# Writing out the chunk loops of the two edge stages of a graph network kernel

## The chip, the cores and the metric

The kernel runs on one core of one Trainium2 chip. A core has a tensor engine (TensorE, PE in the rows; its weight loads stand apart as PEld), a vector engine (VectorE, DVE), a scalar engine (ScalarE, ACT), GpSimd (POOL), and SyncE (SP), which here only issues transfers. Each engine runs its own instruction stream; they meet at semaphores. The metric is the device time of one execution in microseconds (us). The kernel before took 3975.16, 3982.38 and 3998.96 us in three runs; the median is 3982.38.

## The reference, cut to what matters

Two layers, each a graph attention stage and a mixture of experts, over 6250 nodes of 256 features and 106250 edges sorted by destination. The change touches the edge part of the attention alone. For layer 1 (8 heads of 32; layer 0 has 4 heads of 64 and multiplies the weights by `dist`):

```python
ft = (feat @ W).reshape(n, H, D)
a1 = jnp.einsum('nhd,hd->nh', ft, attn_l)
a2 = jnp.einsum('nhd,hd->nh', ft, attn_r)
e = jax.nn.leaky_relu(a1[src] + a2[dst], negative_slope=ALPHA)
m = jax.ops.segment_max(e, dst, num_segments=n)
ex = jnp.exp(e - m[dst])
s = jax.ops.segment_sum(ex, dst, num_segments=n)
alpha = ex / s[dst]
msg = ft[src] * alpha[:, :, None]
out = jax.ops.segment_sum(msg, dst, num_segments=n)
```

## The kernel before, in words

The program runs stage after stage with a barrier between: `begin` builds a table in HBM with one row per node (features and source scores), `edges(0)` does the edge part of layer 0, `nodes` and the expert stages follow, `table` builds the second layer's rows, `edges(1)` does its edge part, and `nodes` and the last experts end the program. In the rows the tiles of the two edge stages begin with e0 and e1; the text calls the stages so.

The edges lie in 832 tiles (TILES) of 128, in 52 chunks (CHUNKS) of 16 tiles (CH). Buffers of a chunk are in a ring of 4 (RING). For each chunk:

- POOL (`gather`, lines 846 to 864) waits until VectorE has finished the chunk that used the slot four chunks ago (semaphore `chunk_done`), copies the chunk's 16 columns of source indices from the table `srcE` on the chip into a ring `idx` (L851), waits for that copy, and issues 16 indirect DMAs (L855). Each brings the 128 source rows of one tile into `g`.
- SP (`load`, from L870) reads the 16 first destinations into registers, waits until the slot is free (L880), and issues the transfers of the penalties, relative positions and destination scores: 25 per chunk in e0, 33 in e1.
- ScalarE, TensorE and VectorE compute the scores of the following chunks between the tiles of the present one, at places of a table written by hand (SCHEDULE). The first step of a chunk's scores is ScalarE's copy `esrc` of the gathered source scores (L908); it stands near the end of the chunk two before the one that it belongs to. Segment maxima come from scans on VectorE and small transposes on TensorE.
- For each of the 16 tiles VectorE makes a one-hot matrix (L1103), ScalarE or VectorE the weighted messages (L1144, L1106), TensorE multiplies both (L1156, L1157), and VectorE adds the product into the accumulator `acc` at the tile's first destination (L1132), three tiles later. A chunk begins on VectorE with a load of the 16 first destinations into registers (L1210) and a small rescale of the accumulator (L1128).

The loops: POOL and SP write the first 4 chunks out and then run a loop of 12 passes with 4 chunks each (L862, L892). VectorE, TensorE and ScalarE run a loop of 12 passes with 4 chunks each (`all_turns`, L1184) and then have the last 4 chunks written out. In the loops the values that the engines wait for are worked out in registers from the pass number; in the parts written out they are constants.

Of the kernel before, what the change touches and what calls it, by code (L numbers as in the profile page):

```python
# [23 lines left out]
I32 = mybir.dt.int32  # L24
U32 = mybir.dt.uint32
# [8 lines left out]
P = 128  # L34
KD = D // P
TILES = 832
CH = 16
CHUNKS = TILES // CH
RING = 4
# [88 lines left out]
def emit(nc, a):  # L128
    k = Kernel(nc, a)
    with k.root:  # L130
# [20 lines left out]
        with k.phase():  # L151
            k.srcE = k.sb("srcE", [P, TILES], I32)
            k.relE = k.sb("relE", [P, TILES])
            k.distE = k.sb("distE", [P, TILES])
            k.n0 = k.sb("n0", [1, TILES], I32)
            k.single_row = k.sb("single_row", [1, TILES])
            k.first_row = k.sb("first_row", [1, TILES])
            k.stage(begin)
            k.stage(edges, 0)
        with k.phase():  # L160
            k.slots = k.sb("slots", [TB, NB, 2], I32)
            k.share = k.sb("share", [TB, NB, 2])
            with k.phase():
                k.w1 = k.sb("f0w1", [P, E, KD, HID])
                k.w2 = k.sb("f0w2", [P, E, KH, D])
                k.best = k.sb("best", [TB, NB, 2])
                k.chosen = k.sb("chosen", [TB, NB, 2])
                k.sent = k.sb("sent", [TB, NB, 2])
                k.run = k.sb("run", [TB, 1, E])
                k.iota8 = k.sb("iota8", [TB, E])  # L170
                k.zero = k.sb("zero", [P, 1, D])
                k.stage(nodes, 0, a["x"], k.x1)
                ffn0(k)
            k.srcE = k.sb("srcE1", [P, TILES], I32)
            k.relE = k.sb("relE1", [P, TILES])
            k.distE = None
            k.n0 = k.sb("n0_1", [1, TILES], I32)
            k.single_row = k.sb("single_row1", [1, TILES])
            k.first_row = k.sb("first_row1", [1, TILES])
            k.stage(reload)  # L180
            k.stage(table, 1, k.x1, a["L1_gnn_W"], a["att1"])
            k.stage(edges, 1)
# [613 lines left out]
def edges(k, layer):  # L796

    nc, a, H = k.nc, k.a, HEADS[layer]
    t = f"e{layer}"
# [3 lines left out]
    S = lambda name: k.sem(f"edge{layer}_{name}")  # L803
    with k.phase():
        g = k.sb(t + "g", [P, RING, CH, W])
        idx = k.sb(t + "idx", [P, RING, CH], I32)
        relc = k.sb(t + "relc", [P, RING, CH])
        relrow = k.sb(t + "relrow", [P, RING, CH * P], BF16)
        pen = k.sb(t + "pen", [R, RING, P])
# [33 lines left out]
        with nc.Block() as block:  # L843
            @block.gpsimd
            def _(pool):
                def gather(c, u, used=True):
                    if used:

                        pool.wait_ge(S("chunk_done"), c - (RING - 1))
                        pool.sem_inc(S("slot_taken"), 1)  # L850
                    nc.gpsimd.tensor_copy(idx[:, u, :], k.srcE[:, bass.ds(c * CH, CH)]).then_inc(S("idx"), 1)  # L851
                    pool.wait_ge(S("idx"), c + 1)
                    pool.sem_inc(S("idx_seen"), 1)
                    for j in range(CH):
                        nc.gpsimd.indirect_dma_start(  # L855
                            g[:, u, j, :], None, k.rows,
                            bass.IndirectOffsetOnAxis(ap=idx[:, u, j:j + 1].bitcast(U32), axis=0),
                        ).then_inc(S(f"gathered{u}"), 16)

                for c in range(RING):  # L860
                    gather(c, c, used=False)
                with pool.Fori(0, CHUNKS // RING - 1) as i:  # L862
                    for u in range(RING):
                        gather(i * RING + (RING + u), u)

            def gathered(eng, c, i, u):

# [2 lines left out]
            @block.sync  # L870
            def _(sp):
                def load(c, i, u, used=True):
                    _, at0 = nc.values_load_multi_w_load_instructions(
                        k.n0[0:1, bass.ds(c * CH, CH)], engines=[ENGINE.SP], min_val=0, max_val=N - 1,
                        skip_runtime_bounds_check_because="destinations are nodes, clamped at zero on the chip")
                    rows = nc.sync.snap(c * CH) if not isinstance(c, int) else c * CH
                    if used:

                        sp.wait_ge(S("weights"), c - (RING - 1))
                        sp.sem_inc(S("loads_free"), 1)  # L880
                    sem = S(f"loaded{u}")
                    sp.dma_start(relrow[:, u, :].rearrange("p (o n) -> p o n", o=1),
                                 k.reld[bass.ds(rows, CH), :].rearrange("(o t) e -> o (t e)", o=1).rearrange("(z o) n -> z o n", z=1).to_broadcast([P, 1, CH * P])).then_inc(sem, 16)
                    for h in range(H):
                        sp.dma_start(pen[h * CH:(h + 1) * CH, u, :], k.seg[bass.ds(rows, CH), :]).then_inc(sem, 16)
                        sp.dma_start(penr[h * CH:(h + 1) * CH, u, :], k.segr[bass.ds(rows, CH), :]).then_inc(sem, 16)
                    for j in range(CH):
                        sp.dma_start(edw[:, u, j, :], k.edst[bass.ds(at0[j], P), :]).then_inc(sem, 16)

                for c in range(RING):  # L890
                    load(c, 0, c, used=False)
                with sp.Fori(0, CHUNKS // RING - 1) as i:  # L892
                    for u in range(RING):
                        load(i * RING + (RING + u), i, u)

            LOADS = 16 * (1 + 2 * H + CH)

# [280 lines left out]

            def all_turns(eng, turn):

                def place(i, u):
                    return i * RING + u, (i + 1 if u >= RING else i) if not isinstance(i, int) else i + u // RING, u % RING

                with eng.Fori(0, CHUNKS // RING - 1) as i:  # L1184
                    for u in range(RING):
                        turn(place(i, u), place(i, u + 1), place(i, u + 2))
                i = CHUNKS // RING - 1
                for u in range(RING):
                    turn(place(i, u), place(i, u + 1) if u + 1 < RING else None, place(i, u + 2) if u + 2 < RING else None)

            @block.vector
            def _(dve):
                for q in range(NSLOT):
                    nc.vector.memset(ps[:, q, :], 0.0).then_inc(S("added"), 1)
                nc.vector.memset(cpen[:, :], -BIG).then_inc(S("carry_init"), 1)
                nc.vector.memset(psFwd, -BIG).then_inc(S("carry_init"), 1)
                nc.vector.memset(psBack, -BIG).then_inc(S("carry_init"), 1)
                nc.vector.memset(frow[:, :], 1.0).then_inc(S("carry_init"), 1)
                dve.wait_ge(S("carry_init"), 4)

                for name in ("diff", "zz0", "carried", "ce"):
                    dve.sem_inc(S(name), 1)
                scores_before("dve", lambda *x: dve_scores(dve, *x))

                for j in range(AHEAD):
                    operands(dve, 0, 0, 0, j)

                def turn(this, following, second):
                    c, i, u = this
                    _, at0 = nc.values_load_multi_w_load_instructions(  # L1210
                        k.n0[0:1, bass.ds(c * CH, CH)], engines=[ENGINE.DVE], min_val=0, max_val=N - 1,
                        skip_runtime_bounds_check_because="destinations are nodes, clamped at zero on the chip")
                    for j in range(CH):
                        dve_tile(dve, c, i, u, j, at0, following)
                        scores_after("dve", lambda *x: dve_scores(dve, *x), following, second, j)
                    dve.wait_ge(S("added"), c * CH + (CH + NSLOT))
                    dve.sem_inc(S("chunk_done"), 1)

                all_turns(dve, turn)

            @block.tensor
            def _(pe):
                pe.sem_inc(S("summed"), NSLOT)
                pe.sem_inc(S("expanded"), 4)
                pe.wait_ge(S("carry_init"), 4)
                scores_before("pe", lambda *x: pe_scores(pe, *x))

                def turn(this, following, second):
                    for j in range(CH):
                        pe_tile(pe, *this, j)  # L1230
                        scores_after("pe", lambda *x: pe_scores(pe, *x), following, second, j)

                all_turns(pe, turn)
# [1093 lines left out]
```

## Time and profile before

| | |
|---|---|
| median of three runs | 3982.38 us |
| lowest, highest | 3975.16, 3998.96 us |
| the profiled execution | 3979.13 us, span 3976.9 us |
| mean granted TensorE clock | 0.840 |
| busy: PE, PEld, DVE, ACT, POOL | 3209.1, 2405.3, 2704.0, 2303.7, 2182.3 us |
| gathers on POOL (L855), e0 and e1 | 813.6 and 836.6 us busy, 832 each |
| accumulator adds on VectorE (L1132), e1 | 902.7 us busy |

Busy shares are means over stages that have different limits, so the table doesn't tell what bounds a stage. The span runs from the first to the last instruction of the profiled execution. In the rows "idle before" is the time in which an engine did nothing just ahead of an instruction, and what stands behind the arrow is what ended it; "issue" means that the engine waited for nothing that the profile shows. The granted clock is 1.00 at 2.4 GHz and 0.50 at 1.2 GHz.

### The profile page before, as it was taken

How to read it: one execution, taken by the hardware profiler on the slowest of the kernel's cores; microseconds unless marked ns; L12 is line 12 of the kernel's file. 1: busy time of each engine (PE TensorE's matmuls, PEld its weight loads, DVE VectorE, ACT ScalarE, POOL GpSimd, SP SyncE). 2: the span in 40 equal slices, each digit the busy share in tenths (PEclk: the TensorE clock that was granted, in tenths of full speed). 3: DMA queues.
4: the chain of work that ended last, by engine and by line, in shares of the span. 5: the costliest groups of instructions: out<-in, count | busy, mean ns of one | idle time of the engine just before them, and what ended most of it. 6: DMA issues, size and time to landing. Idle time of an engine off the chain costs nothing. (4 is left out here: it accounts for less than half of the span.)

```text
span 3976.9 us, 94642 instructions
## 1 busy us (share of the span) xinstructions
PE 3209.1 (81%) x23048; PEld 2405.3 (60%) x23049; DVE 2704.0 (68%) x8344; ACT 2303.7 (58%) x8770; POOL 2182.3 (55%) x2288
## 2 busy tenths in 40 slices
PE   6599989999997782999823288899989989763998
PEld 5366666666665661899822256566666666542998
DVE  5467877777777774444323277888888878786677
ACT  3366766766665211444311178888888888632665
POOL 3677777777772355333265377777777777122000
PEclk9689998999988555999966689999999999755999
DMA  7554554555542432222245455555555554132222
GB/s 173 139 130 126 131 132 126 134 133 131 129 126 79 149 102 69 82 77 79 82 116 140 119 141 144 132 137 131 137 130 139 130 140 122 46 106 85 59 68 66
DMA packets 550623, 458.95 MB, mean 115 GB/s; under 512 B 329673, under 2 KB 474203, under 8 KB 550225
## 3 DMA queue, kind: packets, MB, share of 16 engines
q0 software_dynamic: 105536, 249.16, 23.2%
q1 hardware_dynamic: 444689, 206.25, 20.0%
q14 instruction: 364, 2.98, 0.2%
q8 instruction: 34, 0.56, 0.1%
HBM read 378.65 MB, written 76.21 MB: 114 GB/s over the span
## 5 line engine op out<-in xcount | busy, mean ns | idle before, releaser
L1132 DVE TENSOR_TENSOR acc<-acc,ps 128x384 f32 x1664 | 902.7, 542 | 147.9 <-PE ps L1157 101.0
L855 POOL DMA_INDIRECT e1g<-rows,e1idx x832 | 836.6, 1005 | 290.3 <-issue 244.9
L1144 ACT ACTIVATE e1msg<-e1g,e1wt 128x32 f32<-128x32 f32 x4160 | 907.9, 306 | 138.4 <-PE ps L1157 121.2
L855 POOL DMA_INDIRECT e0g<-rows,e0idx x832 | 813.6, 978 | 289.4 <-issue 247.1
L1144 ACT ACTIVATE e0msg<-e0g,e0wd 128x64 f32<-128x64 f32 x2704 | 690.0, 334 | 141.9 <-PE ps L1157 121.6
L1156 PE MATMUL ps<-e0onehot,e0msg 128*128 128x128 f32 x3328 | 644.1, 321 | 60.7 <-DVE e0onehot L1103 55.6
L1156 PE MATMUL ps<-e1onehot,e1msg 128*128 128x128 f32 x3328 | 615.4, 310 | 89.0 <-DVE e1msg L1106 48.3
L1156 PEld LDWEIGHTS ps<-e1onehot,e1msg 128*128 128x128 f32 x3328 | 468.1, 203 | 210.5 <-issue 77.9
L1156 PEld LDWEIGHTS ps<-e0onehot,e0msg 128*128 128x128 f32 x3328 | 479.5, 208 | 176.3 <-issue 115.5
L1157 PE MATMUL ps<-e0onehot,e0wt 128*4 128x128 f32 x1664 | 341.7, 290 | 0.0
L1157 PE MATMUL ps<-e1onehot,e1wt 128*8 128x128 f32 x1664 | 340.4, 288 | 0.0
L1103 DVE TENSOR_SCALAR e0onehot<-iota_b,e0relc 128x128 f32<-128x128 bf16 x832 | 257.3, 310 | 0.0
L1103 DVE TENSOR_SCALAR e1onehot<-iota_b,e1relc 128x128 f32<-128x128 bf16 x832 | 245.7, 295 | 0.0
L1408 POOL DMA_INDIRECT xs<-n0y,n0rows x100 | 118.2, 1182 | 171.5 <-issue 106.7
L1907 PE MATMUL ps<-f0w,ex_hT 128*128 x896 | 202.3, 379 | 0.0
L1939 ACT ACTIVATE ex_hT<-ps,ex_b1s 128x256 f32<-128x256 f32 x224 | 94.1, 471 | 151.5 <-PE ps L1897 151.4
L1907 PEld LDWEIGHTS ps<-f0w,ex_hT 128*128 128x128 f32 x896 | 166.1, 190 | 20.3
L1897 PE MATMUL ps<-ex_xp,ex_w1p 128*128 128x256 f32 x1344 | 172.8, 285 | 2.2 <-DVE ex_xp L1972 2.2
L1897 PEld LDWEIGHTS ps<-ex_xp,ex_w1p 128*128 128x128 f32 x1344 | 162.8, 190 | 2.7 <-DVE ex_xp L1972 2.6
L1978 DVE TENSOR_TENSOR ex_out<-ps,ex_b 128x512 f32<-128x512 f32 x56 | 38.7, 692 | 182.0 <-PE ps L1907 182.0
L706 PE MATMUL ps<-ident,tab1xn 125*128 125x125 f32 x100 | 24.7, 362 | 162.8 <-DVE tab1xn L569 162.8
L1157 PEld LDWEIGHTS ps<-e1onehot,e1wt 128*8 128x8 f32 x1664 | 89.9, 96 | 108.2 <-issue 17.2
(348 smaller groups left out, 5281.7 us busy)
## 6 DMA issues: line engine op xcount, KB each, us to landing
e0relrow<-rel_rows SPq DMA_DIRECT2D x52, 512.0 KB
e1relrow<-rel_rows SPq DMA_DIRECT2D x52, 512.0 KB
ex_xs<-xs SPq DMA_DIRECT2D x56, 256.0 KB
ys<-ex_out SPq DMA_DIRECT2D x56, 256.0 KB
e0g<-rows,e0idx POOLq DMA_INDIRECT x832
e0edw<-edst SPq DMA_DIRECT2D x832, 3.0 KB
e1g<-rows,e1idx POOLq DMA_INDIRECT x832
e1edw<-edst SPq DMA_DIRECT2D x832, 6.0 KB
```

The lines of the kernel that those rows point to most:

```text
L706: last = nc.tensor.transpose(psT[q][:, h, :], xn[:, u, b, h * P:(h + 1) * P], k.ident[0:TB, 0:TB])
L855: nc.gpsimd.indirect_dma_start(g[:, u, j, :], None, k.rows, bass.IndirectOffsetOnAxis(ap=idx[:, u, j:j + 1].bitcast(U32), axis=0),).then_i ...
L1103: nc.vector.tensor_scalar(onehot[:, j % NSLOT, :], k.iota_b[:, :], relc[:, u, j:j + 1], None, ALU.is_equal).then_inc(S("onehot"), 1)
L1132: nc.vector.tensor_tensor(window, window, aggr[j % NSLOT], ALU.add).then_inc(S("added"), 1)
L1144: last = nc.scalar.activation(msg[:, j % NSLOT, h * DH:(h + 1) * DH], g[:, u, j, h * DH:(h + 1) * DH], ACT.Copy, scale=weight(u, j)[:, h, :])
L1156: nc.tensor.matmul(aggr[q][:, s, :], msg[:, q, s * P:(s + 1) * P], onehot[:, q, :], start=True, stop=True)
L1157: nc.tensor.matmul(aggr[q][0:H, KD, :], hj(wt[:, u, :])[:, :, j], onehot[:, q, :], start=True, stop=True).then_inc(S("summed"), 1)
L1408: nc.gpsimd.indirect_dma_start(k.xs, bass.IndirectOffsetOnAxis(ap=rows[:, u, b, j:j + 1].bitcast(U32), axis=0), y[:, u, b, :], None).then_ ...
L1897: last = nc.tensor.matmul(psH[q][c], w1p[:, q, v, h, c * P:(c + 1) * P], xp[:, q, w, h, :], start=(h == 0 and m == 0), stop=(h == KD - 1 a ...
L1907: last = nc.tensor.matmul(psY[q][:, s, :], hT[:, q, c, s * P:(s + 1) * P], k.w2[:, bass.ds(e, 1), c, :].rearrange("p o n -> p (o n)"), sta ...
L1939: last = nc.scalar.activation(hT[:, q, c, :], psH[q][c], ACT.Gelu, bias=b1s[:, q, c:c + 1])
L1978: nc.vector.tensor_tensor(out[:, q, :, :], psY[q], b2[:, bass.ds(e, 1), :].to_broadcast([P, SUB, D]), ALU.add).then_inc(S("evicted"), 1)
```

## The change

Both edge stages are written out for all 52 chunks on every engine. The ring `idx` and the copy into it are gone: an indirect DMA takes its 128 indices straight from a column of `srcE`. POOL's wait for `chunk_done` stays from the fifth chunk on, and all waits and addresses that came from the pass number are constants. The computation, the order of work on each engine, the gathers and SP's transfers are the same. The diff, whole but for context:

```diff
-        idx = k.sb(t + "idx", [P, RING, CH], I32)
...
-                def gather(c, u, used=True):
-                    if used:
-
-                        pool.wait_ge(S("chunk_done"), c - (RING - 1))
+                for c in range(CHUNKS):
+                    u = c % RING
+                    if c >= RING:
+
+                        pool.wait_ge(S("chunk_done"), c - RING + 1)
                         pool.sem_inc(S("slot_taken"), 1)
-                    nc.gpsimd.tensor_copy(idx[:, u, :], k.srcE[:, bass.ds(c * CH, CH)]).then_inc(S("idx"), 1)
-                    pool.wait_ge(S("idx"), c + 1)
-                    pool.sem_inc(S("idx_seen"), 1)
                     for j in range(CH):
+                        row = k.srcE[:, c * CH + j:c * CH + j + 1].bitcast(U32)
                         nc.gpsimd.indirect_dma_start(
-                            g[:, u, j, :], None, k.rows,
-                            bass.IndirectOffsetOnAxis(ap=idx[:, u, j:j + 1].bitcast(U32), axis=0),
+                            g[:, u, j, :], None, k.rows, bass.IndirectOffsetOnAxis(ap=row, axis=0),
                         ).then_inc(S(f"gathered{u}"), 16)
-
-                for c in range(RING):
-                    gather(c, c, used=False)
-                with pool.Fori(0, CHUNKS // RING - 1) as i:
-                    for u in range(RING):
-                        gather(i * RING + (RING + u), u)
...
-                    rows = nc.sync.snap(c * CH) if not isinstance(c, int) else c * CH
+                    rows = c * CH
...
-                for c in range(RING):
-                    load(c, 0, c, used=False)
-                with sp.Fori(0, CHUNKS // RING - 1) as i:
-                    for u in range(RING):
-                        load(i * RING + (RING + u), i, u)
+                for c in range(CHUNKS):
+                    load(c, c // RING, c % RING, used=c >= RING)
...
-                def place(i, u):
-                    return i * RING + u, (i + 1 if u >= RING else i) if not isinstance(i, int) else i + u // RING, u % RING
-
-                with eng.Fori(0, CHUNKS // RING - 1) as i:
-                    for u in range(RING):
-                        turn(place(i, u), place(i, u + 1), place(i, u + 2))
-                i = CHUNKS // RING - 1
-                for u in range(RING):
-                    turn(place(i, u), place(i, u + 1) if u + 1 < RING else None, place(i, u + 2) if u + 2 < RING else None)
+                def place(c):
+                    return (c, c // RING, c % RING) if c < CHUNKS else None
+
+                for c in range(CHUNKS):
+                    turn(place(c), place(c + 1), place(c + 2))
```

## Rows read from the trace of the kernel before

**Rows 1.** The page's 40 slices of the span: busy tenths of POOL, granted clock.
```profile
POOL 3677777777772355333265377777777777122000
PEclk9689998999988555999966689999999999755999
```

**Rows 2.** Groups on POOL: busy us, mean ns | idle before, what ended it.
```profile
L855 POOL DMA_INDIRECT e1g<-rows,e1idx x832 | 836.6, 1005 | 290.3 <-issue 244.9 <-POOL e1idx L851 42.4 <-DVEq L1217 3.0
L855 POOL DMA_INDIRECT e0g<-rows,e0idx x832 | 813.6, 978 | 289.4 <-issue 247.1 <-POOL e0idx L851 41.4 <-DVEq L1217 0.9
...
L851 POOL COPY e1idx<-srcE 128x16 int32 (+1 forms) x52 | 12.3, 236 | 8.6 <-POOLq L113 8.4
...
L851 POOL COPY e0idx<-srcE 128x16 int32 (+1 forms) x52 | 11.7, 225 | 5.4 <-POOLq L113 5.3
```

**Rows 3.** Timeline of POOL in e0: start us, us, instruction, idle before.
```profile
1200.41 0.95 POOL L855 DMA_INDIRECT e0g<-rows,e0idx  x1 [0.30 <-issue]
1201.36 0.21 POOL L851 COPY e0idx<-srcE 128x16 int32 x1
1202.36 1.09 POOL L855 DMA_INDIRECT e0g<-rows,e0idx  x1 [0.79 <-POOL e0idx L851]
```

**Rows 4.** POOL's waits for finished chunks: us in total, times, longest.
```profile
POOL e0g L855 <- DVEq L1217: 0.9, 3, 0.3
...
POOL e1g L855 <- DVEq L1217: 3.0, 10, 0.3
```

**Rows 5.** The gathers' line: ns min/median/max, first and last start in us.
```profile
L855 POOL DMA_INDIRECT e0g<-rows,e0idx x832: 950/957/1489, 108.8 to 1221.6; - x167
L855 POOL DMA_INDIRECT e1g<-rows,e1idx x832: 950/957/1705, 2257.2 to 3394.3; - x167
```

**Rows 6.** Timelines of ACT and PE: the score copy, the transpose that needs it.
```profile
1075.01 0.30 ACT L908 COPY e0esrc<-e0g 128x64 f32<-128x64 f32 x1 [2.48 <-DMA e0g<-rows,e0idx]
...
1227.33 0.29 ACT L908 COPY e0esrc<-e0g 128x64 f32<-128x64 f32 x1
...
3398.36 0.42 ACT L908 COPY e1esrc<-e1g 128x128 f32<-128x128 f32 x1 [1.69 <-DMA e1g<-rows,e1idx]
...
1075.45 0.27 PE L941 MATMUL ps<-ident,e0esrc 128*64 128x128 f32 x1 [2.06 <-ACT e0esrc L908]
```

**Rows 7.** Windows: length, busy PE, PEld, DVE, ACT, POOL, clock, DMA share, GB/s.
```profile
637.70:656.90 19.20, 18.50 (x159) 12.57 (x159) 16.42 (x58) 14.33 (x61) 14.27 (x16) 1.00 0.53 133
656.90:679.60 22.70, 19.34 (x164) 12.97 (x163) 16.48 (x58) 16.19 (x67) 17.02 (x19) 1.00 0.55 135
679.60:701.30 21.70, 20.38 (x153) 13.73 (x154) 16.66 (x58) 12.75 (x53) 15.19 (x18) 0.84 0.46 123
...
1196.30:1215.00 18.70, 18.20 (x159) 12.40 (x159) 16.35 (x58) 14.11 (x59) 14.04 (x15) 1.00 0.38 102
...
1106.90:1136.20 29.30, 27.97 (x147) 18.44 (x148) 17.26 (x58) 12.30 (x50) 21.18 (x23) 0.52 0.47 119
2464.40:2489.20 24.80, 19.55 (x163) 13.10 (x161) 18.13 (x60) 20.54 (x96) 18.50 (x21) 1.00 0.56 140
3300.10:3320.50 20.40, 18.79 (x159) 12.86 (x159) 18.12 (x59) 18.61 (x88) 15.31 (x17) 1.00 0.54 138
...
2305.00:3440.00 1135.00, 1028.01 (x8100) 702.11 (x8100) 933.39 (x3038) 966.08 (x4497) 812.55 (x845) 0.93 0.51 129
```

**Rows 8.** Timeline of DVE: the rescale at a chunk's head, idle before it.
```profile
656.89 0.16 DVE L1128 TENSOR_TENSOR acc<-acc,ps 128x3 f32 x1 [1.19 <-issue]
...
679.59 0.16 DVE L1128 TENSOR_TENSOR acc<-acc,ps 128x3 f32 x1 [4.73 <-issue]
...
2489.19 0.16 DVE L1128 TENSOR_TENSOR acc<-acc,ps 128x3 f32 x1 [5.24 <-issue]
```

**Rows 9.** SP's waits in 2300 to 3400 us: us in total, times, longest.
```profile
SPq L880 <- DVEq L1062: 118.4, 32, 7.8
```

**Rows 10.** The line that loads a chunk's 16 first destinations: ns min/median/max.
```profile
L1210 DVEq TENSOR_LOAD <-n x104: 1093/1101/1353, 154.3 to 3422.8; - x104
```

## The prediction

> **What bounds the kernel now.** I read the page's 40 slices first. POOL stands at seven tenths in slices 3 to 12 and 24 to 34, the two edge stages, and lower elsewhere [rows 1]; these stages, e0 and e1, take some 1110 and 1140 us of the span, and the change touches nothing outside them. Seven tenths looks like slack, so the second view is POOL's own groups [rows 2]: 832 gathers per stage at 978 ns (e0) and 1005 ns (e1), each with about 0.30 us of idle before it that ends in "issue", which is no wait for anyone. The timeline shows the pattern without a hole: a gather, 0.30 us, a gather; and after 16 of them an index copy and 0.79 us until the next gather, because that gather waits for the copy [rows 3]. The waits of POOL for the slot to come free (DVE's count of finished chunks) add up to 0.9 and 3.0 us per stage [rows 4]. So POOL is never held up by those who consume. Its gathers start from 108.8 to 1221.6 and from 2257.2 to 3394.3 us [rows 5]; with one us for the last that is 1113.8 and 1138.1 us, or 21.4 and 21.9 us for each of 52 chunks. POOL sets the pace of both stages.
>
> The other side confirms it. ScalarE's copy of the source scores is the first reader of a chunk's gather; in some chunks it waits for the landing, as at 1075.01 (2.48 us) and 3398.36 (1.69 us), and TensorE then idles with it (2.06 us at 1075.45) [rows 6]. And the chunks' own periods, the windows from one rescale of the accumulator (L1128) to the next, are shorter than POOL's when nothing disturbs them: 19.2 us in e0 and 20.4 us in e1 at a granted clock of 1.00 [rows 7].
>
> But the compute engines lose time where the loop turns. Before L1128 VectorE is idle 1.19 us in an ordinary chunk, 4.73 us after the return in e0 and 5.24 us in e1 [rows 8]; the chunk that ends there takes 22.7 instead of 19.2 us, in e1 24.8 instead of 20.4; and the next chunk runs at a clock of 0.84 and takes 21.7 [rows 7]. A return thus costs 3.5 + 2.5 = 6.0 us in e0, and 4.4 + 2.5 = 6.9 in e1 (the 2.5 taken over). Spread over four chunks the compute pace is 19.2 + 1.5 = 20.7 in e0 and 20.4 + 1.7 = 22.1 in e1, against POOL's 21.4 and 21.9. e1 is balanced between two bounds; e0 is POOL's.
>
> **Part 1: gathers take their index from the table.** It removes 52 copies per stage and the wait behind each. Copies: 11.7 and 12.3 us; idle behind them 41.4 and 42.4 us [rows 2]; together 53.1 and 54.7 us, 1.02 to 1.05 per chunk. What stays is the ordinary 0.30 between two gathers [rows 3], 52 x 0.30 = 15.6. Saved: 37.5 in e0 and 39.1 in e1, sum 76.6 us. The gather itself reads 128 indices from one column of a tile on the chip in either form; no row shows it reading from the table. The nearest rows bound it: 950 ns at the least, 1489 and 1705 at the most [rows 5]. I take the unchanged means, because source, destination and size are the same; 832 gathers at the median 957 would give 17 and 40 us more.
>
> **Part 2: no loop on POOL and SP.** POOL's wait for a free slot stays, now against a constant. Behind it on POOL are queued 16 gathers, and for those ScalarE and VectorE wait. It takes 0.9 and 3.0 us now [rows 4]. With POOL's pace at 21.4 - 37.5/52 = 20.7 and 21.9 - 39.1/52 = 21.2 us the slots must come free faster; whether they do is part 3. SP has slack: in e1, where it issues most, it waits 118.4 us for the weights of an earlier chunk [rows 9], and loses nothing by constants. I cost it at nothing; the cover is that wait, and if it were gone SP could lag 118/52 = 2.3 us per chunk before anyone noticed.
>
> **Part 3: no loop on VectorE, ScalarE, TensorE.** Eleven returns per stage (twelve passes) go, at 6.0 and 6.9 us: 66 and 76 us of compute time. The last four chunks are already written out in the kernel before, so the trace shows the new form: 18.7 us per chunk at a clock of 1.00, 0.5 under the loop's 19.2 [rows 7]. The load of the 16 window starts (1.10 us on VectorE [rows 10]) stays in every chunk. Compute then needs 18.7 in e0 and at most 20.4 in e1, below POOL's 20.7 and 21.2. So this part is worth nothing by itself, but it lets e1 follow the faster POOL; with the loops kept, e1 would stay at 22.1.
>
> The Trainium skill (Runtime: NRT & Kernel Launch, Instruction fetch mechanics) says that a taken branch whose target lies outside the fetched window has to fetch it before it goes on, and that this is a reason to unroll fully. The 4.73 us agree with it. By that rule the returns themselves are the gain, 66 + 76 = 142 us, a time of 3837; rows 3 and 4 leave it rival (e).
>
> **Sum.** Profiled run 3979.1 (span 3976.9 and 2.2 around it): 3979.1 - 76.6 = 3902.5. The last chunk's score copy starts 5.7 us after the last gather's start in e0 without waiting, in e1 4.1 us after it with a wait for the landing [rows 5, 6]; so in e0 up to 1.6 us more may come back, if compute is caught up there. The median of the three runs is 3.3 above the profiled one. These two are small, point opposite ways and stay out: 3902.
>
> **Rivals.** (a) Forecast, POOL stays the bound: 3902. For it: rows 3 and 4. Chance 0.66.
>
> (b) TensorE's clock makes compute the bound. When POOL starves compute, TensorE idles some 2 us; a chunk with a clock of 0.52 takes 29.3 us instead of 19.2 [rows 7], of which 0.48/0.5 = 96% are at the lower of the two levels, 1.2 GHz; 1 us there costs 10.1 / (29.3 x 0.96) = 0.36. Over e1's chunks the clock is 0.93, so 0.07/0.5 of 1135 us, 159, are at 1.2 GHz: 57 us lost, 1.1 per chunk. If all of it stayed without the returns, e1 would need 21.5, and its gain shrinks from 39 to (21.9 - 21.5) x 52 = 21 us: 3979 - 37 - 21 = 3921, and with full slots making POOL wait up to 3945. Against it: these drops follow idle stretches, and starvation comes only when compute is ahead, so it repairs itself. Chance 0.18.
>
> (c) The change doesn't shorten the gap: the wait at the head of a chunk costs what the copy cost. Then POOL's pace stays and the time is 3979. Against it: the same wait is there already and costs 0.9 and 3.0 us [rows 4]. Chance 0.06.
>
> (d) Slower: straight-line code stalls the engines for its instructions as a return does now. One such stall in every second chunk gives e0 18.7 + 3.0 = 21.7 and e1 20.4 + 3.5 = 23.9, so (0.3 + 2.0) x 52 = 120 us more: 4099. It decides from one stall in 2.2 chunks in e0 (2.7 / 6.0) and one in 4.6 in e1 (1.5 / 6.9). Against it: the written-out chunk of 18.7 us [rows 7]. Chance 0.05.
>
> (e) More gain: the returns' cost comes back in full because POOL gets out of the way too, its gathers coming down to their median, 957 ns [rows 5]: 3902 - 57 = 3845, below which POOL bounds again. Against it: the gathers above the median carry the 57 us now, and nothing in the change takes away what lengthens them. Chance 0.05.
>
> **How the numbers follow.** Range 3880 to 3945: below, the 1.6 us of the tail, the spread of the three runs (3975 to 3999) and a part of (e); above, all of (b); (c), (d) and most of (e) are outside, 0.15. A difference of 0.5% (20 us) is about what a measurement of this kernel can tell. Faster: (a), (e) and nearly all of (b), 0.88; same: (c) and the rest of (b), 0.07; slower: (d), 0.05.
>
> **What would show it.** Right: on POOL 0.30 us before every gather, 20.7 and 21.2 us per 16, no copy; before L1128 about 1.2 us always; score copies waiting for landings in more chunks than before, since compute is ahead. Wrong: waits of POOL for finished chunks of more than some 10 us per stage (b); 1 us before each chunk's first gather (c); VectorE or TensorE idle 3 us on "issue" at places that aren't the head of a chunk (d).

## The result and the profile after

The kernel after took 3884.07 us (median of four runs, 3880.10 to 3886.04), the kernel before 3981.78 beside it: a ratio of 0.9747, interval 0.9715 to 0.9778. The forecast was 3902 in a range of 3880 to 3945. The sign and the bound were right, and the gain was some 20 us larger than worked out. The profiled execution took 3886.04 us (span 3884.3), 93.1 less than the one of before.

The page's slices of POOL and of the granted clock, kernel after; POOL still has seven tenths in both edge stages, as in [rows 1]:

```profile
POOL 3677777777771345333265377777777777022000
PEclk9698989998988555999956679999999999755999
```

The gathers as groups on POOL (busy us, mean ns | idle before them and what ended it), as in [rows 2]:

```profile
L853 POOL DMA_INDIRECT e1g<-rows,srcE x832 | 838.8, 1008 | 262.5 <-issue 249.4 <-POOLq L113 9.2 <-DVEq L1201 4.0
L853 POOL DMA_INDIRECT e0g<-rows,srcE x832 | 815.5, 980 | 261.2 <-issue 249.1 <-POOLq L113 7.9 <-DVEq L1201 4.3
```

The same line by its instructions (ns min/median/max, first and last start), as in [rows 5]:

```profile
L853 POOL DMA_INDIRECT e0g<-rows,srcE x832: 950/957/1644, 113.0 to 1180.7; - x167
L853 POOL DMA_INDIRECT e1g<-rows,srcE x832: 949/957/1590, 2212.3 to 3303.6; - x167
```

The copies and the 41.4 and 42.4 us behind them are gone, the gathers themselves are unchanged (980 and 1008 ns on average against 978 and 1005), and POOL waits 4.3 and 4.0 us per stage for finished chunks, little more than the 0.9 and 3.0 of [rows 4]. From the first gather's start to the last one's end it is 1068.9 us in e0 and 1092.2 in e1, against 1113.8 and 1138.2: 44.9 and 46.0 us less, 90.9 of the 93.1.

How those 90.9 us come together is read from the starts and ends of all gathers. Before the first gather of a chunk POOL stood 1.02 us (e0) and 1.05 us (e1) on average, copy included; now it stands 0.305. Over 51 chunk heads that is 36.6 and 38.2 us, the forecast's Part 1. The rest is something that the forecast did not see. In the kernel before, the **second** gather of chunks 7, 12, 17 and so on to 47, nine per stage, 80 gathers apart, started not 0.30 but some 1.45 us after the end of the first (one of the 18 only 1.11). Timeline of POOL (start, length, instruction, idle before), before, at the head of chunk 7:

```profile
256.05 0.20 POOL L851 COPY e0idx<-srcE 128x16 int32 x1
257.04 0.99 POOL L855 DMA_INDIRECT e0g<-rows,e0idx  x1 [0.79 <-POOL e0idx L851]
259.48 1.25 POOL L855 DMA_INDIRECT e0g<-rows,e0idx  x1 [1.45 <-issue]
261.04 0.96 POOL L855 DMA_INDIRECT e0g<-rows,e0idx  x1 [0.30 <-issue]
```

And the same two gathers after (the second of chunk 7 is the one at 257.84):

```profile
255.32 0.95 POOL L853 DMA_INDIRECT e0g<-rows,srcE  x1 [0.31 <-issue]
256.57 0.96 POOL L853 DMA_INDIRECT e0g<-rows,srcE  x1 [0.30 <-issue]
257.84 0.96 POOL L853 DMA_INDIRECT e0g<-rows,srcE  x1 [0.30 <-issue]
```

All 18 are gone: nine times some 1.15 us above the ordinary 0.30, together 10.3 us in e0 and 10.2 in e1. Then e0 is 36.6 + 10.3 less 1.9 for the slightly longer gathers (815.5 against 813.6 us) = 45.0, measured 44.9; e1 is 38.2 + 10.2 - 2.2 = 46.2, measured 46.0.

On the side of compute, ScalarE's waits for landings, before (L908) and after (L896), and VectorE's idle time at the chunks' heads after (us in total, times, longest):

```profile
ACT e1esrc L908 <- DMA e1g<-rows,e1idx: 73.3, 18, 34.9
...
ACT e0esrc L908 <- DMA e0g<-rows,e0idx: 58.6, 13, 29.9
...
ACT e1esrc L896 <- DMA e1g<-rows,srcE: 111.2, 40, 34.1
ACT e0esrc L896 <- DMA e0g<-rows,srcE: 90.8, 31, 31.8
...
DVE acc L1116 <- issue: 108.4, 104, 1.4
```

The rescale (now L1116) has 1.04 us before it on average and never more than 1.4, where [rows 8] shows 4.73 and 5.24. The score copies wait for their gathers 31 times in e0 and 40 in e1, instead of 13 and 18: compute is ahead and starves. The windows over the chunks of e0 and e1 (columns as in [rows 7]):

```profile
159.00:1223.00 1064.00, 1017.64 (x8102) 690.56 (x8101) 852.55 (x2934) 741.88 (x3046) 780.57 (x796) 0.92 0.52 131
2259.00:3350.00 1091.00, 993.16 (x8103) 687.36 (x8102) 929.35 (x3039) 965.09 (x4498) 803.15 (x796) 0.96 0.54 135
```

The clock rose, in e1 from the 0.93 of [rows 7] to 0.96.

### The profile page after: what moved, and what is told of

It reads as the page before. It is cut to its first block and busy times, and to the rows that moved or that the text cites. A ratio compares the mean times of both kernels' runs of the same rounds, so it can differ in the third digit from the quotient of the medians.

```text
span 3884.3 us, 84992 instructions
## 1 busy us (share of the span) xinstructions
PE 3161.9 (81%) x23048; PEld 2387.6 (61%) x23049; DVE 2695.9 (69%) x8344; ACT 2300.7 (59%) x8770; POOL 2163.1 (56%) x2184
## 5 line engine op out<-in xcount | busy, mean ns | idle before, releaser
L853 POOL DMA_INDIRECT e1g<-rows,srcE x832 | 838.8, 1008 | 262.5 <-issue 249.4
L853 POOL DMA_INDIRECT e0g<-rows,srcE x832 | 815.5, 980 | 261.2 <-issue 249.1
L1144 PE MATMUL ps<-e1onehot,e1msg 128*128 128x128 f32 x3328 | 594.1, 303 | 70.6 <-DVE e1msg L1094 35.5
L1144 PE MATMUL ps<-e0onehot,e0msg 128*128 128x128 f32 x3328 | 627.2, 314 | 7.5 <-DVE acc L1120 1.3
L1144 PEld LDWEIGHTS ps<-e1onehot,e1msg 128*128 128x128 f32 x3328 | 453.8, 198 | 178.1 <-DVE acc L1120 103.4
L1144 PEld LDWEIGHTS ps<-e0onehot,e0msg 128*128 128x128 f32 x3328 | 467.1, 203 | 117.2 <-issue 62.2
L1859 POOL TENSOR_TENSOR ex_w1p<-f0w,ex_w1p 128x1024 fp32r<-128x1024 f32 x56 | 132.7, 2370 | 40.4 <-ACT ex_w1p L1915 40.4
```

What stands on the lines that cost most here:

```text
L853: nc.gpsimd.indirect_dma_start(g[:, u, j, :], None, k.rows, bass.IndirectOffsetOnAxis(ap=row, axis=0),).then_inc(S(f"gathered{u}"), 16)
L1144: nc.tensor.matmul(aggr[q][:, s, :], msg[:, q, s * P:(s + 1) * P], onehot[:, q, :], start=True, stop=True)
L1859: nc.gpsimd.tensor_tensor(w1p[:, q, 1, :, :], mine, w1p[:, q, 0, :, :], ALU.subtract).then_inc(S("w1p"), 1)
```

## The experiments

The theory: POOL's issue of gathers is the bound of both stages; its saving is the gap at each chunk's head plus 18 stalls; the loops of the other engines cost nothing by themselves, but would hold compute back behind the faster POOL. Open were which edit took the stalls away, and what the loops are worth.

**POOL alone as after, all other engines with their loops** (`e1_pool_only`):

```diff
-                for c in range(CHUNKS):
-                    turn(place(c), place(c + 1), place(c + 2))
+                with eng.Fori(0, CHUNKS // RING - 1) as i:
+                    for u in range(RING):
+                        turn(place(i, u), place(i, u + 1), place(i, u + 2))
...
```

> POOL alone as in the changed kernel (written out, indices from the table, no copy); SP, VectorE, TensorE and ScalarE keep their loops. If POOL sets the pace and the returns of the compute loops are hidden behind it with little to spare: e0 follows POOL down to about 20.7 us per chunk, e1 stays at the compute pace of about 22 us, where it was, so some 37 us less than before, 3945 (3925 to 3965), and POOL waits for finished chunks in e1. If the copies are the whole gain: 3884. If the returns are the whole gain: 3982.

Measured 3941.76 (3915.86 to 3956.09), ratio 0.9899 (0.9836 to 0.9963). The gain of 37 us is thus known only roughly, as the four runs lie 40 us apart. The sum was met, but not its parts, read in the profiled execution (3935.51 us): the gathers took 1099.9 us in e0 and 1102.9 in e1, so e0 gained 14 us and e1 35, the other way round than expected. POOL's groups in it, and a window over one chunk of e0:

```profile
L853 POOL DMA_INDIRECT e0g<-rows,srcE x832 | 810.6, 974 | 296.0 <-issue 251.3 <-DVEq L1208 38.0 <-POOLq L113 6.7
L853 POOL DMA_INDIRECT e1g<-rows,srcE x832 | 834.1, 1002 | 277.9 <-issue 253.9 <-DVEq L1208 14.9 <-POOLq L113 9.1
...
407.90:437.20 29.30, 27.89 (x147) 18.35 (x148) 17.06 (x57) 12.22 (x50) 20.98 (x22) 0.51 0.48 122
```

With the returns kept, POOL waits for finished chunks, 38.0 and 14.9 us. In e0 three chunks of 29.3 us, this one at a granted clock of 0.51, stand right behind a return; they make up most of the way from the ordinary pass of four (19.1, 19.1, 22.5, 21.8: a mean of 20.6) to e0's mean of 21.3 us. In e1 a return costs less than I had read: the chunk that it ends takes 23.6 us on average over the eleven, the next one 21.5, against 20.5 undisturbed, so 3.1 + 1.0 = 4.1 us and not 6.9. Of the 18 stalls only six were there. Four, of 1.5 us, stand right behind heads at which POOL had just stood idle 1.3 to 4.8 us and not 0.30 (chunks 17, 32, 37 of e0, put down to VectorE, and 32 of e1); two, of 1.04 us (37 and 42 of e1), have no such pause before them. POOL also paused at 14 heads off this beat of five chunks, and no stall followed there.

**The other engines written out, POOL as before** (`e2_loops_off_only`):

```diff
+                    nc.gpsimd.tensor_copy(idx[:, u, :], k.srcE[:, bass.ds(c * CH, CH)]).then_inc(S("idx"), 1)
+                    pool.wait_ge(S("idx"), c + 1)
...
+                with pool.Fori(0, CHUNKS // RING - 1) as i:
+                    for u in range(RING):
+                        gather(i * RING + (RING + u), u)
...
```

> POOL keeps its loop, the copy and the wait behind it; SP, VectorE, TensorE and ScalarE are written out. If POOL sets the pace: 21.4 and 21.9 us per chunk as before, 3975 to 3985, with compute starved for gathers in nearly every chunk. If the returns of the compute loops lie on the path: 3884 to 3930.

Measured 3972.73 (3967.91 to 3976.86), ratio 0.9982 (0.9962 to 1.0001). Its waits:

```profile
DVE acc L1125 <- issue: 106.8, 104, 1.4
...
ACT e0esrc L905 <- DMA e0g<-rows,e0idx: 120.4, 34, 30.1
ACT e1esrc L905 <- DMA e1g<-rows,e1idx: 119.3, 37, 34.6
...
POOL e1g L855 <- POOL e1idx L851: 42.4, 52, 0.9
POOL e0g L855 <- POOL e0idx L851: 41.4, 52, 0.9
```

The returns are gone (no idle time before the rescale, here L1125, exceeds 1.4 us), compute is ahead (34 and 37 waits for a landing), and the gathers still take 1113.4 and 1133.6 us. By the medians the loops alone are worth 6 us, not clear of noise: the interval of the ratio goes from a gain of 15 us to none. POOL is the bound. Each part alone gives 37 and 6 us, both together 98.

**After with copy and wait put back, still written out** (`e3_copy_back`):

```diff
+                    nc.gpsimd.tensor_copy(idx[:, u, :], k.srcE[:, c * CH:(c + 1) * CH]).then_inc(S("idx"), 1)
+                    pool.wait_ge(S("idx"), c + 1)
+                    pool.sem_inc(S("idx_seen"), 1)
...
-                        row = k.srcE[:, c * CH + j:c * CH + j + 1].bitcast(U32)
+                        row = idx[:, u, j:j + 1].bitcast(U32)
```

> The changed kernel, written out everywhere, with the copy of the 16 index columns and the wait for it put back on POOL. Every chunk pays 1.02 to 1.05 us instead of 0.30: 77 us more than the changed kernel, 3961. The stall of 1.45 us before every 80th gather of the kernel before, which the changed kernel doesn't show, is open: if it came with POOL's loop, 3961; if it comes with the copies, 9 x 1.15 us more per stage, 3982.

Measured 3970.46 (3965.82 to 3976.71), ratio 0.9976 (0.9959 to 0.9992), between the two expectations; the trace decides. POOL at the head of chunk 7:

```profile
256.30 0.21 POOL L852 COPY e0idx<-srcE 128x16 int32<-128x16 int32 x1
257.30 0.99 POOL L857 DMA_INDIRECT e0g<-rows,e0idx  x1 [0.79 <-POOL e0idx L852]
259.74 0.96 POOL L857 DMA_INDIRECT e0g<-rows,e0idx  x1 [1.45 <-issue]
```

All 18 stalls are back, at the same gathers, without a loop. So copy and wait are enough to bring them, and since they sit alike in a loop of four chunks and in straight code, they do not belong to a place in the instruction stream. This run differs from `e2_loops_off_only` by POOL's loop alone, and the gathers took 1114.1 and 1132.0 us against 1113.4 and 1133.6: that loop costs nothing here. The 86 us over after are the gaps (38.4 + 38.2) and the stalls (20.8), less 12 for shorter gathers (976 and 997 ns).

**After with the copy put back, into a tile that nobody reads, and no wait** (`e5_copy_unwaited`):

```diff
+        idx = k.sb(t + "idx", [P, TILES], I32)
...
+                    nc.gpsimd.tensor_copy(idx[:, c * CH:(c + 1) * CH], k.srcE[:, c * CH:(c + 1) * CH]).then_inc(S("idx"), 1)
```

> The changed kernel with the copy of 16 index columns on POOL back, into a place that nobody reads and with no wait for it; the gathers read the table. If the dear part of the old copy was the wait that emptied POOL's stream: only the copy's own 0.21 us per chunk remain, 104 x 0.21 = 22 us more than the changed kernel, 3906, and no stall of 1.45 us anywhere. If the copy itself is dear, or switching between a copy and a gather: 77 to 86 us more, 3961 to 3970.

Measured 3886.26 (3881.71 to 3895.22), ratio 0.9743 (0.9707 to 0.9778): against the 3884.07 of after nothing is lost that is clear of noise. Its POOL at one of the 52 copies:

```profile
313.07 0.95 POOL L855 DMA_INDIRECT e0g<-rows,srcE  x1 [0.30 <-issue]
314.03 0.30 POOL L852 COPY e0idx<-srcE 128x16 int32<-128x16 int32 x1
314.50 0.98 POOL L855 DMA_INDIRECT e0g<-rows,srcE  x1 [0.16 <-issue]
315.78 0.96 POOL L855 DMA_INDIRECT e0g<-rows,srcE  x1 [0.30 <-issue]
```

The copy starts as soon as the gather before it ends and takes the place of the ordinary 0.30 us; the head costs 0.48 us in e0 and 0.38 in e1 on average, and no stall appears. Against 0.305 that is 13 us over both stages, where I had priced the copies at 22; by the medians the run is 20 us under its expectation. What was dear is the wait for POOL's own result, not the copy.

**Copy and wait in every fifth chunk alone**, one execution each: in chunks 7, 12 to 47, whose second gathers had stalled (`e6_copy_at_80th`), and one chunk later (`e7_copy_past_80th`; the last two lines are its edit to the first):

```diff
+                    waits = c % 5 == 2 and c >= 7
+                    if waits:
+                        nc.gpsimd.tensor_copy(idx[:, u, :], k.srcE[:, c * CH:(c + 1) * CH]).then_inc(S("idx"), 1)
+                        pool.wait_ge(S("idx"), (c - 2) // 5)
...
-                    waits = c % 5 == 2 and c >= 7
+                    waits = c % 5 == 3 and c >= 7
```

> The changed kernel with the awaited copy back in 9 chunks of each stage, 7, 12, 17 and so on to 47, in which the kernel before had the 1.45 us stall at the second gather. Theory: something of 1.15 us falls due after every 80 gathers, and it is hidden while POOL's stream runs without a break and exposed where a break came just before. Then all 18 stalls come back: 18 x (0.75 + 1.15) = 34 us more than the changed kernel, 3918. Rival: the stall needs 80 gathers and 5 copies: then one or two stalls per stage at most and 18 x 0.75 = 14 us more, 3898.

> As the run with copies in chunks 7, 12, 17, but one chunk later: 8, 13, 18 and so on to 48. If what falls due after every 80 gathers is exposed only by a break just before it, no stall of 1.45 us shows, and only the copies cost: 18 x 0.75 = 14 us more than the changed kernel, 3898. If the copies bring the stall wherever they stand, 18 stalls show here too and the time is 3918.

Measured 3915.93 and 3886.85. POOL around the first two gathers of chunk 7, in the first of them:

```profile
251.27 0.21 POOL L854 COPY e0idx<-srcE 128x16 int32<-128x16 int32 x1
252.28 0.98 POOL L859 DMA_INDIRECT e0g<-rows,e0idx  x1 [0.79 <-POOL e0idx L854]
254.71 0.98 POOL L859 DMA_INDIRECT e0g<-rows,e0idx  x1 [1.46 <-issue]
```

and in the second:

```profile
250.10 0.96 POOL L859 DMA_INDIRECT e0g<-rows,srcE  x1 [0.30 <-issue]
251.37 0.95 POOL L859 DMA_INDIRECT e0g<-rows,srcE  x1 [0.30 <-issue]
```

Nine awaited copies per stage bring back all 18 stalls when they stand at these heads, and none one chunk later. So every 80 gathers something falls due at POOL that costs 1.15 us right behind a pause and nothing when gathers follow one another (the two stalls of 1.04 us in `e1_pool_only` are the exceptions). The second run came out 11 us under its expectation: its awaited copies cost the 14 us foreseen (7.7 and 6.7 us more between the gathers than in after), but its gathers were 9.7 us shorter in all, and it is a single execution.

**Half of the gathers left out** from the fifth chunk on, so half of the rows used are stale (`e4_half_gathers`):

```diff
-                    for j in range(CH):
+                    for j in range(0, CH, 1 if c < RING else 2):
...
```

> The changed kernel with only the eight even tiles of a chunk gathered from the fifth chunk on; the odd tiles use the rows that lie in the slot from earlier, so that part of the computation is left out. POOL then needs some 10 us per chunk and can't bound. If POOL sets the pace of the changed kernel, the stages fall to the compute pace of 18.7 us (e0) and about 20.0 us (e1): 48 x (20.6 - 18.7) + 48 x (21.0 - 20.0) = 139 us less, 3745. If another engine sets it, 3884 stays.

Measured 3741.38 (3736.16 to 3745.01), ratio 0.9399 (0.9358 to 0.9440). A chunk of e0 and one of e1, and POOL's waits for VectorE:

```profile
312.40:331.10 18.70, 18.39 (x159) 12.54 (x160) 16.35 (x58) 14.33 (x60) 7.66 (x9) 1.00 0.39 93
2331.40:2351.30 19.90, 18.57 (x161) 12.94 (x160) 17.77 (x59) 18.66 (x89) 7.68 (x9) 1.00 0.39 96
...
POOL e1g L853 <- DVEq L1201: 458.3, 47, 10.5
POOL e0g L853 <- DVEq L1201: 391.4, 45, 9.0
```

Now POOL waits at nearly every head, and compute runs 18.7 and 19.9 us per chunk at a clock of 1.00 with hardly a break: by the records only 13 us per stage were at 1.2 GHz, where after has 161 in e0 and 79 in e1. The gathers left out thus cost after 143 us, and the low clock in after comes with starvation. Half of the gathered bytes are gone too, so this run alone doesn't tell POOL's issue from the transfer; the last experiment does for e0, with the same bytes and a longer issue. The stalls (1.85 us here) came every 96 gathers and not every 80, so what falls due does not go by the count of gathers alone.

**One of VectorE's operations in another form** (`e8_onehot_by_tensor_tensor`). Beside L979, the comparison of 128x2048 elements, the gathers of after that overlap it in time are longer, 1130 (e0) and 1197 ns (e1) on average against 965 and 995 for the others. The edit makes it an operation of two tensors:

```diff
...
-                    nc.vector.tensor_scalar(pt[:, :], relrow[:, u, :], k.part[:, :], None, ALU.is_equal).then_inc(S("pt"), 1)
+                    nc.vector.tensor_tensor(pt[:, :], relrow[:, u, :], part_b[:, :].to_broadcast([P, CH * P]), ALU.is_equal).then_inc(S("pt"), 1)
...
```

> The changed kernel with VectorE's large one-hot (L979, 128x2048 bf16 against a column) made by tensor_tensor against a broadcast column in bf16, and not by tensor_scalar. Gathers that overlap it are the long ones now: by the trace of the changed kernel some 13 us of the excess over 957 ns per gather in e0 and as much in e1 lie beside it. If the form of this instruction is what holds the gathers up and POOL sets the pace: up to 26 us less, 3858 to 3875. If tensor_tensor holds them up as long, or takes so much longer that VectorE falls behind: 3884 or more.

Measured 4137.14 (4131.78 to 4141.57), ratio 1.0374 (1.0345 to 1.0403). The line's instructions in after (L979) and in this run (L980), POOL beside the one that VectorE started at 2968.59, and POOL at the head of chunk 17 of e1:

```profile
L979 DVE TENSOR_SCALAR e0pt<-e0relrow,part x52: 734/746/974, 127.9 to 1181.0; 128x2048 bf16<-128x2048 bf16 x52
...
L980 DVE TENSOR_TENSOR e0pt<-e0relrow,e0part_b x52: 2271/2284/2293, 121.7 to 1260.4; 128x2048 bf16<-128x2048 bf16 x52
L980 DVE TENSOR_TENSOR e1pt<-e1relrow,e1part_b x52: 2271/2272/2293, 2317.4 to 3552.3; 128x2048 bf16<-128x2048 bf16 x52
...
2967.29 0.95 POOL L854 DMA_INDIRECT e1g<-rows,srcE  x1 [0.30 <-issue]
2968.55 3.14 POOL L854 DMA_INDIRECT e1g<-rows,srcE  x1 [0.30 <-issue]
2971.99 0.96 POOL L854 DMA_INDIRECT e1g<-rows,srcE  x1 [0.30 <-issue]
...
2690.77 0.95 POOL L854 DMA_INDIRECT e1g<-rows,srcE  x1 [2.94 <-DVEq L1204]
2693.22 0.95 POOL L854 DMA_INDIRECT e1g<-rows,srcE  x1 [1.50 <-issue]
```

The operation takes 2.28 instead of 0.74 to 0.77 us on average, and a gather issued as it begins takes 3.14 us. Gathers beside it average 1785 ns in e0 and 2379 in e1; all 832 average 1089 and 1092, which at 16 per chunk with 0.30 between is 22.3 us in e0, the pace measured there: the time of issue on POOL sets it. This form is worse for POOL, not better, and in e1 POOL also waits 71.8 us for finished chunks. It shows that some of the time of gathers above their median comes from VectorE's work beside them.

The run also bears on the stalls, as POOL has no copy in it. In e0 it never pauses at a head, and none of the nine stalls is there. In e1 it paused 0.5 to 2.9 us at eight of the nine heads (12 to 47, but not 7), and just these eight stalls are there, of 1.50 us (the last 1.80); some 30 pauses at other heads brought none. So the pause is enough, without copy or wait for POOL's own result.

## Why the prediction was nearly right

The mechanism held, and the time lies in the range, but 4 us above its lower end, and that is in part luck: the range reached down so far for the tail, the spread of the runs and a part of (e), and it was the stalls, which it didn't know, that took the time there.

**What bounds the kernel:** right. With POOL's stream as before nothing moves (`e2_loops_off_only`), with half the gathers the time falls by 143 us (`e4_half_gathers`), and with a longer issue and the same bytes e0 follows the issue (`e8_onehot_by_tensor_tensor`).

**Part 1** named the right mechanism and mis-sized one term of its sum: the gap at the chunks' heads was worth 74.8 us (36.6 + 38.2), forecast 76.6, but "what stays is the ordinary 0.30 between two gathers" left out the second gather of every fifth chunk, 20.5 us in all. [rows 3] show one chunk's head, and what they show holds for 43 chunks in 52. The waits of POOL in before (us in total, times, longest) would have told; the last line is of after:

```profile
POOL e0g L855 <- issue: 247.1, 777, 1.5
POOL e1g L855 <- issue: 244.9, 770, 1.5
...
POOL e0g L853 <- issue: 249.1, 817, 0.3
```

The longest "issue" is 1.5 us, five times the ordinary, and 247.1/777 is 0.318, where after has 249.1/817 = 0.305: 0.013 too much on 777 gathers, 10 us per stage. From the forecast 3902.5 the profiled run follows as 3902.5 - 20.5 (stalls) + 1.8 (gaps) + 4.1 (longer gathers) - 2.2 (outside the gathers) = 3885.7; measured 3886.0. That a gather reading from the table costs what it cost from the ring, where no row could show it, was right within 3 ns.

**Part 2:** right; POOL's wait for slots takes 4.3 and 4.0 us, POOL's own loop costs nothing (`e3_copy_back` beside `e2_loops_off_only`), and with its gathers at 0.305 us apart throughout POOL is held up by no transfer of SP.

**Part 3:** right that the loops are worth next to nothing alone (6 us, not clear of noise) and that writing them out is needed for the rest (`e1_pool_only` keeps 37 of 98 us). Wrong in the price of a return in e1, 4.1 us and not 6.9: [rows 8] hold the longest return of the stage (5.24, where the waits of before in e1 have 5.2 as the longest), and the 2.5 us for the chunk behind it were taken over from e0, where in e1 it was 1.0. With 22.1 us per chunk expected for e1 with loops, 21.4 were measured. In e0 the ordinary pass was priced right (20.7, measured 20.6), but the chunks of 29.3 us were not in it. One pass was the sample: of the eleven chunks behind a return in e0 the kernel before took 20.8 to 29.3 us each, and the one of 29.3 at 1106.90 in [rows 7] is one of them, used there for the price of the clock alone. The rule cited from the Trainium skill (Runtime: NRT & Kernel Launch, Instruction fetch mechanics) agrees with the traces as far as the returns go, since written out no idle time before the rescale exceeds 1.4 us; that it is the fetch that fills the idle time of a return, no run shows. The time by that rule, 3837, was not reached, because POOL stands in the way.

**The rivals.** (b), the clock making compute the bound, fell: time at 1.2 GHz in the chunks went down, from 211 to 161 us in e0 and 155 to 79 in e1, and POOL waits under 10 us per stage for finished chunks. (c) fell with 0.305 us at the heads, (d) with no idle time above 1.5 us on VectorE or TensorE that ended in "issue". (e) did not happen: the gathers grew by 3 ns. The 20 us beyond the forecast look like a part of (e) by their size, and aren't.

## What to carry to other kernels

When an engine of many equal instructions sets the pace, count the gaps of all its instructions and not those of one sample: a mean gap of 0.318 us instead of 0.305 was 20 us over both stages. A wait of an issuing engine for its own small result can cost more than the work: on POOL the copy unwaited cost at most 0.18 us per chunk, with the wait 0.75, and a stall where the pause fell at a bad gather. Where two engines are near to one bound, edits are worth less apart (37 and 6 us) than together (98), so one that measures nothing alone may still be needed.

## What was unexpected

Every 80 gathers (96 with half of them left out) a gather issued right behind a pause started 1.15 us late (1.55 in the run with 96). With no pause just before, as in after, it wasn't late, but for two of 1.04 us in `e1_pool_only`. The two runs with awaited copies in every fifth chunk show that the place of the pause decides, and e1 of `e8_onehot_by_tensor_tensor` that a pause without a copy does as much; what falls due there was not found, and no run separates the candidates.

A tensor_scalar of 128x2048 bf16 on VectorE went with gathers of 1130 to 1197 ns beside it, and the same comparison as a tensor_tensor, three times as long, with gathers of 1785 to 2379 ns. Whether an operation of the same length without the second tensor would do as much was not tried.
